# A round trip of 256 KB through DRAM, moved from SP's DMA queue to ScalarE's, beside the weight loads of a mixture of experts

## The edit

The last batch's heads are written by one DMA of 256 KB in place of four of 64 KB, and this write and the read of `mixed` are issued by ScalarE, from its own instruction stream: the write ahead of the small exponential of the router, then a wait for its landing and the read, and behind them the rounding of `w2` of experts 0 and 1 (`split_w2`). SP has only the weight loads left, so that `w2` of expert 2 is issued right behind `w1` of expert 2. The write waits for both halves of `o2`; before, the first two parts waited for the first half.

```diff
--- before.py
+++ after.py
@@ -302,17 +302,6 @@
                 sp.wait_ge(heads_out, n * 16 + 16)
                 take_mixed(n)
 
-            def last_heads(n):
-
-                for i in range(2):
-                    sp.wait_ge(o2_part, i + 1)
-                    for k in range(2 * i, 2 * i + 2):
-                        sp.dma_start(heads_d[n].rearrange("(g k) t d -> k t g d", k=G)[k],
-                                     o2[:, :].rearrange("p (g k d) -> p k g d", k=G, d=DH)[:, k, :, :]
-                                     ).then_inc(heads_out, 16)
-                sp.wait_ge(heads_out, n * 16 + 4 * 16)
-                take_mixed(n)
-
             def take_mixed(n):
 
                 sp.dma_start(mixed[:, :], heads_d[n].rearrange("h t d -> (h t d)").rearrange("(p c) -> p c", c=D)
@@ -371,7 +360,6 @@
                 load_up(s, s, up_in[s])
                 load_down(s, s, down_in[s])
             load_up(2, 2, up_in[2])
-            last_heads(NB - 1)
             load_down(2, 2, down_in[2])
             sp.wait_ge(scattered, NB * 16)
             for k in range(3):
@@ -627,8 +615,15 @@
                     nc.scalar.activation(w2_hi[k % 2][:, some, :], w2_sb[k % 3][:, some, :], ACT.Copy
                                          ).then_inc(w2_high, 1)
 
+            last = NB - 1
+            act.wait_ge(o2_part, 2)
+            act.dma_start(heads_d[last].rearrange("h t d -> t h d"),
+                          o2[:, :].rearrange("t (h d) -> t h d", d=DH)).then_inc(heads_out, 16)
             act.wait_ge(lg_ready, 1)
             nc.scalar.activation(r_b[:, 0:NB - 1, :], r_a[:, 0:NB - 1, :], ACT.Exp).then_inc(lg_ready, 1)
+            act.wait_ge(heads_out, NB * 16)
+            act.dma_start(mixed[:, :], heads_d[last].rearrange("h t d -> (h t d)").rearrange("(p c) -> p c", c=D)
+                          ).then_inc(heads_in, 16)
             act.wait_ge(o2_done, NB)
             split_w2(0)
             split_w2(1)
```

## What the kernel has to compute

```python
def _L0_xattn_ref(queries, keys, values, Wq, bq, Wk, bk, Wv, bv, Wo, bo):
    ...
    sm = jnp.einsum('nlhd,nshd->nlhs', q, k) / math.sqrt(D)
    sm = jax.nn.softmax(sm, axis=1)
    attn = jnp.einsum('nlhs,nshd->nlhd', sm, v).reshape(N, L, H * D)
    return attn @ Wo + bo

def _L0_attn_ref(hidden_states, w_qkv, b_qkv):
    ...
    out = out.transpose(0, 2, 1, 3, 4).reshape(b, n, h * d)
    return out

def _L0_ffn_ref(x, Wr, br, W1, b1, W2, b2):
    ...
    expert = jnp.argmax(probs, axis=-1)
    max_prob = jnp.take_along_axis(probs, expert[:, None], axis=-1)
    h = jax.nn.relu(jnp.einsum('td,edh->teh', tokens, W1) + b1[None])
    y = jnp.einsum('teh,ehd->ted', h, W2) + b2[None]
    out = jnp.take_along_axis(y, expert[:, None, None], axis=1)[:, 0, :]
    return (out * max_prob).reshape(x.shape)

x = x + _L0_xattn_ref(_layernorm(x), ctx_1024, ctx_1024, ...)
x = x + _L0_attn_ref(_layernorm(x), L0_attn_w_qkv, L0_attn_b_qkv)
x = x + _L0_ffn_ref(_layernorm(x), L0_ffn_Wr, ...)
```

## The kernel as it stood

| | |
|---|---|
| median of 3 runs | 779.24 us (777.17 to 780.54) |
| profiled execution: its own time, its span | 780.15 us, 778.4 us |
| mean granted TensorE clock | 0.989 of full speed |
| TensorE (PE) busy over the span | 96% |
| VectorE (DVE), ScalarE (ACT) busy | 59%, 59% |
| DMA, 624 to 630 us | 400 GB/s, its 16 engines full |
| DMA, 630 to 636 us | 152 GB/s, 0.56 busy |
| DMA, 680 to 700 us | 374 GB/s, its 16 engines full |
| granted clock, 636 to 642 us and 642 to 648 us | 0.71 and 0.50 |

### Its profile

One profiled execution on the slowest core, in us unless ns is written; L12 is line 12 of the kernel. 1 busy time (PEld: TensorE's weight loads), 2 busy tenths in 40 slices (PEclk: granted clock), 3 DMA queues, 4 the chain that ended last, 5 costly groups with the idle time before them and its releaser, 6 DMA issues.

```text
span 778.4 us, 19381 instructions
## 1 busy us (share of the span) xinstructions
PE 746.7 (96%) x7708; PEld 625.8 (80%) x7708; DVE 457.9 (59%) x832; ACT 459.9 (59%) x2158; POOL 182.3 (23%) x144
## 2 busy tenths in 40 slices
PE   8999999999999999999999999999997879989997
PEld 7887877778877777787878778887886769988996
DVE  5566655546467554646755556566453465858774
ACT  2557647786467778746786876478676140332420
POOL 1325315322122323202242222123211013010101
PEclk9999999999999999999999999999999998999999
DMA  9711003413032412111431412031000987899930
GB/s 308 287 44 32 25 28 69 144 35 110 2 105 60 137 52 87 55 56 37 129 82 56 136 27 85 2 110 28 2 3 6 382 285 199 314 385 393 400 129 13
DMA packets 42732, 94.18 MB, mean 121 GB/s; under 512 B 13070, under 2 KB 14094, under 8 KB 42640
## 3 DMA queue, kind: packets, MB, share of 16 engines
q1 hardware_dynamic: 41344, 89.77, 34.6%
q0 software_dynamic: 1296, 3.15, 1.7%
HBM read 71.90 MB, written 22.32 MB: 121 GB/s over the span
## 4 chain that ended last, share of the span: by engine, by line
PE 72%; DVE 5%; DMA 4%; ACT 3%; issue 2%; SPq 1%; POOL 0%; POOLq 0%; DVEq 0%; ACTq 0%
PE ps_proj L1228 20%; PE ps_proj L1209 18%; PE ps_s L1246 8%; PE ps_pv L1273 7%; PE ps_s L1519 6%; PE ps_pv L1533 4%; PE ps_m L1369 3%; ACT e_sb L546 2%; DMA b<-in_b 2%; PE ps_m L1344 1%; DMA out<-y,xs 1%; DVE s L825 1%; PE ps_m L1357 1%; DVE nm L824 1%; SPq L310 1%
## 5 line engine op out<-in xcount | busy, mean ns | idle before, releaser
L546 ACT ACTIVATE e_sb<-ps_s,nmax 128x128 f32<-128x128 f32 x1012 | 355.2, 405 | 159.8 <-DVE nmax L752 159.8
L546 ACT ACTIVATION_READ_ACCUMULATOR e_sb<-ps_s,nmax 128x1 f32 x1012 | 247.9, 245 | 0.0
L752 DVE TENSOR_REDUCE nmax<-ps_s 128x4 f32<-128x512 f32 x253 | 157.1, 683 | 67.2 <-PE ps_s L1246 67.2
L444 POOL TENSOR_TENSOR v_scaled<-v_raw,rz 128x512 f32<-128x512 f32 x64 | 68.1, 1064 | 411.2 <-issue 249.9
L1228 PE MATMUL ps_proj<-wv_hi,ctx_hi 128*128 128x512 f32 x256 | 103.2, 403 | 0.0
L1228 PE MATMUL ps_proj<-wv_hi,ctx_lo 128*128 128x512 f32 x256 | 100.1, 391 | 0.0
L1228 PE MATMUL ps_proj<-wv_lo,ctx_hi 128*128 128x512 f32 x256 | 100.0, 391 | 0.0
L1209 PE MATMUL ps_proj<-ctx_hi,wk_hi 128*128 128x512 f32 x240 | 96.9, 404 | 0.0
L1209 PE MATMUL ps_proj<-ctx_hi,wk_lo 128*128 128x512 f32 x240 | 93.6, 390 | 0.0
L1209 PE MATMUL ps_proj<-ctx_lo,wk_hi 128*128 128x512 f32 x240 | 93.6, 390 | 0.0
L736 DVE TENSOR_SCALAR kt<-ps_proj,bk_col 128x512 f32<-128x512 f32 x60 | 44.7, 747 | 64.2 <-PE ps_proj L1209 64.0
(11 more groups left out here) (205 smaller groups left out, 978.1 us busy)
## 6 DMA issues: line engine op xcount, KB each, us to landing
w<-in_w SPq DMA_DIRECT2D x18, 2048.0 KB, 10.9
slots<-x_row SPq DMA_DIRECT2D x32, 513.0 KB, 7.1
ctx_raw<-in_ctx_t SPq DMA_DIRECT2D x32, 512.0 KB, 4.6
xs<-slots SPq DMA_DIRECT2D x9, 513.0 KB, 5.9
wqkv<-in_wqkv_t SPq DMA_DIRECT2D x1, 3072.0 KB, 15.3
b<-in_b SPq DMA_DIRECT2D x9, 256.0 KB, 11.9
wkv_raw<-in_wk SPq DMA_DIRECT2D x2, 512.0 KB, 5.5
wq_sb<-in_wq SPq DMA_DIRECT2D x1, 1024.0 KB, 7.8
```

The costliest lines, as they stand in the source:

```text
L444: nc.gpsimd.tensor_tensor(out=v_scaled[:, t % 2, :].rearrange("p (h d) -> p h d", d=DH), in0=v_raw[:, t % 4, :].rearrange("p (h d) -> p h ...
L546: last = nc.scalar.activation(e_sb[:, t % 2, h * L:(h + 1) * L], banks[k][:, g, :], ACT.Exp, bias=nmax[:, t % 2, h:h + 1], scale=1.0, accu ...
L752: nc.vector.tensor_reduce(nmax[:, t % 2, :].rearrange("p (g k) -> p k g", k=G)[:, k, :], banks[k][:, :, :], AX, ALU.max, negate=True).then ...
```

## Expected

The prediction took a serial chain from the last batch's heads through `mixed` to bound the end. Landing 637 + 8.3 - 641.1 gave about +4 us, hence 783.5 us, range 776 to 788.5.

## Measured

The edit cost 1.3% of the run time.

The changed kernel takes 790.11 us (median of 4 runs, 788.72 to 790.30) against 779.89 us (4 runs, 777.17 to 782.16): a ratio of 1.0128, 95% interval 1.0089 to 1.0168. It is slower by about 10 us.

A forecast was written before the change was run, and what follows sets the result against it.

The forecast's parts named there:

- the chain runs from the heads through `mixed`, the router, the first expert and its store to the fifth expert's weights: From the last batch's heads to the kernel's end: what `mixed` gains or loses should arrive at the end in full.
- the rounding moves onto the chain: On ScalarE: converting w2, 7.29 us, stands behind the wait for the write, so `xn_t` comes 8.3 us after landing, before 5.25.
- VectorE's `w_low` and `x_row` move behind it: On VectorE: `w_low`, 2.28 us, moves behind ScalarE's first conversion of w2, and `x_row` stands behind `w_low`.
- The landing of the write at 637 us: Last batch's heads written to DRAM: landing taken as 637 us, against 635.82 before; break-even at 632.8.
- the two ends: Write's landing: 630.0 us at best, as on an idle queue; about 641 if small pieces share evenly with 2.3 MB more weights.
- the same sum: Delay of `xn_t`: landing at 637 plus 8.3 minus 641.1, today's ready time, about +4 us.
- an earlier landing would make the kernel faster: Write overtakes weights, lands at 630; `xn_t` 2.8 us sooner, TensorE's low-clock gap shrinks: about 775 us; faster given 0.11.

## Looking back

### Why the prediction fell short: two costs, one taken too small

The main cause of the 10 us: `w2` of the third expert, 2.3 MB, now flows ahead of and beside the write of the last batch's 256 KB, and the write lands only when the DMA engines have worked it all off, 39.3 us after the end of cross attention instead of 34.35 (+4.9). The second cause is the order on ScalarE: 7.3 us of rounding stand behind the wait for the write, which takes the landing-to-`xn_t` step from 5.25 to 8.23 us (+3.0). Undone one at a time on the changed kernel (790.11 us), holding these weights back until the heads have been read gives 785.0 us, putting the rounding ahead of the wait gives 786.9, and both together give 778.49, no difference from the kernel before (ratio 0.9985, 0.9957 to 1.0013). Both causes are shown by that. They do not simply add up: one at a time they give back 5.1 and 3.2 us, together 11.6, and where the 3.3 us between come from was not tried.

- That the chain runs from the heads through `mixed`, the router, the first expert and its store to the fifth expert's weights, and carries a delay to the end in full: right for this change. The delay at the first expert's rows was 7.1 us, at the end of the profile 9.7. Nothing of it was absorbed; 2.6 us were added. One link was misread: the prediction has TensorE wait for the fifth expert's weights until 696 us, but it is ScalarE that waits for them; TensorE stands until 701.49, because ScalarE rounds these weights ahead of the fourth expert's hidden values, which TensorE needs.
- That the rounding moves onto the chain, with `xn_t` 8.3 us behind the landing: right, 8.23 measured. That VectorE's `w_low` and `x_row` move behind it: right (`x_row` 4.6 us behind the landing), but hidden behind ScalarE.
- The landing of the write at 637 us: this is the step that failed. The prediction gave the two ends, 630 if the write overtakes the weights from its own queue and about 641 if its pieces share evenly with them, and took a value between without a reason for it. It landed at 640.17, the upper end. The pieces do share evenly, one packet of 128 bytes for one packet of weights (359 and 359 from 634 to 636 us), and so the write gets past none of the wait: with the same weights in front it landed 39.3 and 39.5 us after cross attention from ScalarE's queue, issued at 628.5 and at 625.7 us, and 39.7 from SP's, where it stands strictly behind them. With 641 in the same sum the forecast is 641 + 8.3 - 641.1 = 8.2 us, some 787 us, in place of +4. The Trainium skill, "DMA: Bandwidth & Descriptors", section "Issuing engines are not separate DMA queues", says that DMAs started by different engines run on the same 16 DMA engines and interleave, so that a second issuing engine saves issue time alone; these three landings and the packets counted by queue agree.
- That an earlier landing would make the kernel faster, with a fuller clock on top (775 us was named for a landing at 630): the mechanism holds, but the change goes the other way. With the kernel before and `w1` of the third expert moved behind the heads, the write landed at 629.7 us, the clock stayed full from 636 to 648 us, and the kernel took 773.2 us (ratio 0.991, 0.9881 to 0.9939).
- What the prediction had no term for: the last 2.6 us. 1.6 us of it is the fourth expert's second half, which runs at half clock at first (0.55 granted from 710 to 712 us), after the 3.13 us for which TensorE waits behind that rounding of the fifth expert's weights. In the kernel before the wait is about the same (3.00 us) and the clock held in the profile; in each of the five other kernels it fell after a wait of 2.5 to 3.1 us at this place or, in the one of 773.2 us, one expert earlier. The other 1.0 us lies between the first expert's rows and the landing of the fifth expert's `w2`; 0.6 us of it is that load's own time, 15.56 us against 14.93. The kernel with both causes undone had the low clock there and a load of 15.71 us too, and took 778.49 us. So these 2.6 us are part of the difference of the two profiles, and are not shown to come from the change.

The low clock that the changed kernel's profile shows at 606 to 616 us (0.50 at the lowest) looks like a third cause, since it makes the heads 2.3 us late. It is not: in the kernel that differs only in rounding ahead of the wait, the clock was full there, the write was issued 2.8 us sooner, and it landed at 640.42 us in place of 640.17.

### What to carry to other kernels

Here a small transfer on the critical path, in pieces of 128 bytes, that was issued while the DMA engines were full landed only when the bytes queued before it had been worked off, and another engine's queue did not get it past them. What helped was to issue the bulk that was not needed yet behind it. A wait for a DMA in ScalarE's instruction stream held everything behind it (7.3 us of rounding): before moving such a wait, list what that engine does during it today, and put that work ahead of the wait. When a landing can lie at either of two ends that are 11 us apart, find out which traffic it shares the engines with and forecast that end, not the middle.

### What the runs showed of the hardware

- 256 KB in pieces of 128 bytes took 3.2 us to land on idle DMA engines, 8.7 and 9.2 us from ScalarE's queue with the rest of the third expert's first half under way, and 11.6 and 14.7 us with the second half as well. The last two differ by their start alone: they landed 39.3 and 39.5 us after cross attention.
- While weights kept the DMA engines full, the write from the second queue moved no packet in its first 3 us, and then one for each packet of weights, 128 bytes for about 2 KB: 359 and 359 from 634 to 636 us in the changed kernel, 366 and 366 from 633 to 635 us in the one that rounds first. With 937 and with 1355 of its 2064 packets through at 637 us, it landed at 640.17 and at 640.42 us; why the last ones came no sooner is not shown.
- Moving about 2.1 to 2.3 MB ahead of the write or behind it moved its landing by 5 to 6 us each time (28.75, 34.35, 39.7 us with SP issuing all), about what these bytes take at the 400 GB/s of that stretch (an estimate of 5.3 to 5.8 us).
- The granted clock fell to 0.50 near 606 us in two of seven profiles, with the same code there in all seven. Behind TensorE's pause of 2.5 to 3.1 us before a second half (the fourth expert's; in the kernel of 773.2 us the third's) it fell in six of seven, and the one pause after which it held, 3.00 us, was not the shortest: after 2.50, 2.65 and 2.85 us it fell. The Trainium skill, "TensorE: Matmul & The Clock Gate", section "Part 1: The HAM clock gate", says of the clock's rise once matmuls begin that its moment varies from run to run; of a fall after a pause, as here, there is one profile to a kernel, and they bear out only that equal code can get either.
